# Choosing two of eight experts by rank over all pairs, beside the exponential, in an eight-core transformer kernel

**Trace summary.** The page is one execution under the profiler, slowest core; times in us unless marked ns, Lnnn a source line. Parts: engine busy times, 40 slices in busy tenths (PEclk is TensorE's granted clock), DMA queues, the critical chain, the costliest instruction groups (busy, mean ns, idle before and its releaser), DMA issues.

```text
span 1602.3 us, 22120 instructions; the slowest of 8 cores (1591.9 to 1602.3 us)
## 1 busy us (share of the span) xinstructions
PE 1415.1 (88%) x7206; PEld 884.7 (55%) x7206; DVE 1136.8 (71%) x1707; ACT 982.3 (61%) x1788; POOL 802.2 (50%) x634
## 2 busy tenths in 40 slices
PE   3699999878899999899899999889999999975975
PEld 2455455445566665565555665565555665643545
DVE  4587776558869767587869766578869866756745
ACT  4258677878665765458565755548555765544853
POOL 5314000053776985145666975244566975223861
PEclk9679999889999999899999999899999999987997
DMA  3745303042423202573413202464323201634202
GB/s 92 123 97 117 72 1 64 18 109 57 108 62 80 46 1 60 136 176 87 91 41 81 54 1 57 129 169 105 73 54 86 54 1 45 151 108 93 54 1 60
DMA packets 97601, 120.72 MB, mean 75 GB/s; under 512 B 22776, under 2 KB 65184, under 8 KB 97488
## 3 DMA queue, kind: packets, MB, share of 16 engines
q1 hardware_dynamic: 97232, 119.24, 32.3%
q10 hardware_dynamic: 256, 0.07, 0.0%
HBM read 47.70 MB, written 2.33 MB: 31 GB/s over the span
## 4 chain that ended last, share of the span: by engine, by line
PE 56%; DVE 11%; DMA 8%; ACT 7%; SPq 6%; POOL 6%; issue 5%; ACTq 0%; DVEq 0%; POOLq 0%
PE psA L2150 9%; PE psA L2099 6%; PE psA L2130 6%; PE psA L2131 5%; PE psA L1901 4%; PE psA L2211 4%; PE psA L1919 3%; POOL xw L1498 3%; PE psA L1930 3%; PE psA L2047 3%; PE psA L2048 3%; PE psA L2049 3%; DMA rbp<-rab 3%; DVE mxp L2471 2%; DMA qs<-qs 2%
## 5 line engine op out<-in xcount | busy, mean ns | idle before, releaser
L1498 POOL TENSOR_TENSOR xw<-xw,prob 128x512 f32<-128x512 f32 x284 | 368.8, 1299 | 59.9 <-ACT prob L1708 24.4
L1708 ACT ACTIVATE prob<-psA 128x512 f32<-128x512 f32 x480 | 269.7, 595 | 184.4 <-PE psA L2131 151.7
L2150 PE MATMUL psA<-prob,vv 128*64 128x256 f32 x1920 | 252.0, 389 | 3.1 <-DVE inner L2589 2.8
L2429 DVE RECIPROCAL rden<-psA 128x256 f32<-128x256 f32 x104 | 182.4, 1754 | 82.7 <-PE psA L2165 80.5
L2471 DVE TENSOR_REDUCE mxp<-psA 128x1 f32<-128x512 f32 (+2 forms) x356 | 215.4, 665 | 26.5 <-PE psA L2099 25.7
L2099 PE MATMUL psA<-ks,qs 128*128 128x512 f32 (+3 forms) x624 | 197.7, 399 | 34.6 <-ACT psA L1721 25.8
L2130 PE MATMUL psA<-qs,ks 128*128 128x512 f32 x480 | 215.8, 450 | 11.3 <-ACT psA L1734 4.8
L1721 ACT ACTIVATE psA<-maskq 128x512 f32<-128x512 bf16 (+1 forms) x288 | 156.9, 562 | 76.9 <-DVE mxp L2471 46.8
L2131 PE MATMUL psA<-qs,ks 128*128 128x512 f32 x480 | 191.6, 399 | 0.0
L2376 DVE TENSOR_REDUCE mxp<-psA 128x1 f32<-128x1024 f32 x128 | 152.1, 1220 | 46.7 <-PE psA L1901 46.6
L1498 POOL TENSOR_TENSOR xw<-prob 128x512 f32<-128x512 f32 x92 | 119.3, 1298 | 130.8 <-ACT prob L1708 100.5
(11 more groups left out here) (215 smaller groups left out, 2411.4 us busy)
## 6 DMA issues: line engine op xcount, KB each, us to landing
qs<-qt SPq DMA_DIRECT2D x96, 256.0 KB, 4.3
rbp<-rab SPq DMA_DIRECT2D x112, 192.0 KB, 3.6
spread<-routing_weights SPq DMA_DIRECT2D x48, 256.0 KB, 3.8
est<-in_L_ffn_wg SPq DMA_DIRECT2D x56, 128.0 KB, 2.3
est<-in_L_ffn_wu SPq DMA_DIRECT2D x56, 128.0 KB, 2.7
ed<-in_L_ffn_wd SPq DMA_DIRECT2D x56, 128.0 KB, 2.9
qs<-qs SPq DMA_DIRECT2D x24, 256.0 KB, 4.9
qst<-thi SPq DMA_DIRECT2D x32, 128.0 KB, 3.3
```

The lines of the kernel that those rows point to most:

```text
L1498: g.tensor_tensor(total, before, prob[:, x % PLACES, :], ALU.add).then_inc(s_su, 1)
L1708: act(prob[:, x % PLACES, :], psS[:, x % 2, :], ACT.Exp, scale=float(HD) ** -0.5).then_inc(s_ex, 1)
L2150: ins = mm(psO[T % 2][c * HD:(c + 1) * HD, 0:2 * P], vv[:, kt, g * HD:(g + 1) * HD], prob[:, x % PLACES, c * 2 * P:(c + 1) * 2 * P], start ...
L2429: vec.reciprocal(rden[:, T % 2, :], psO[T % 2][:, 2 * P:4 * P]).then_inc(s_rd, 1)
```

**Starting point.**

| | us |
|---|---|
| timed runs | 1608.02, 1604.81, 1718.77 |
| median | 1608.02 |
| the profiled execution | 1604.16 |
| its span, slowest core (3) | 1602.3 |
| spans of the eight cores | 1591.9 to 1602.3 |

**Task.**

```
def _moe(x, wr, wg, wu, wd):
    logits = x @ wr                                   # 8 per token
    probs = softmax(logits, axis=-1)
    topv, topi = top_k(probs, 2)
    topv = topv / sum(topv)
    comb = sum(one_hot(topi, 8) * topv[..., None], axis=-2)
    out = zeros_like(x)
    for e in range(8):
        h = silu(x @ wg[e]) * (x @ wu[e])
        out = out + comb[..., e:e + 1] * (h @ wd[e])
    return out
```

**Patch.** The choice is made by counting. For each token and each pair of experts (e, f), the difference of logit f and logit e is formed; the count of f whose logit is larger, or equal with a lower index, is the rank of e; the experts with rank under 2 keep their exponentials, which are divided by their sum. This needs no exponential up to the last steps, so five steps form a new stage `Gr` that follows `Ga` and runs beside `Ge`; four steps are left in `Gb`. In all 12 steps stand where there were 19. Six tiles of `rt` become two; the logits, the ranks, the kept values and the 256 differences of a row lie in the logits' own PSUM bank, at columns 64, 96, 128 and 160 on; `own` is a second copy of the logits, in SBUF; `tie` is a new SBUF tile. A table `earlier` (15 small memsets at the start) takes the place of `order` (8). The bank is now free for the second half's transposes after the last step of the first half's routing, not after the first. In the planner `Gb` costs 850 and `Gr` 1700 where `Gb` was 4200, `Gb` is no more in `PORT`, and leads, slacks and the cost of a turn of the array are other numbers, so all queues of the four layers are drawn anew.

```diff
-         ("vector", "Wb"): 3100, ("vector", "Gb"): 4200, ("sync", "Aw"): 6300, ("land", "Aw"): 3700, ("sync", "Ew"): 1300, ("land", "B"): 3300}
+         ("vector", "Wb"): 3100, ("vector", "Gr"): 1700, ("vector", "Gb"): 850, ("sync", "Aw"): 6300, ("land", "Aw"): 3700, ("sync", "Ew"): 1300, ("land", "B"): 3300}
...
-PORT = ("K", "Gb", "Wb", "R", "Zb", "X", "Nb", "Zr")
-NETWORK_SLACK = {"tensor": 130, "scalar": 370, "vector": 220, "gpsimd": 1830, "sync": 20}
-NETWORK_LEAD = {("tensor", "D"): -600, ("tensor", "G"): 77700, ("tensor", "Gt"): -2300, ("tensor", "J"): -1200, ("tensor", "M"): 800,
...
-NETWORK_TURNING = 2630
+PORT = ("K", "Wb", "R", "Zb", "X", "Nb", "Zr")
+NETWORK_SLACK = {"tensor": 150, "scalar": 370, "vector": 170, "gpsimd": 440, "sync": 210}
+NETWORK_LEAD = {("tensor", "D"): -900, ("tensor", "O"): -1200, ("tensor", "P"): -7400, ("tensor", "S"): -1000, ("tensor", "V"): -100,
...
+NETWORK_TURNING = 4360
...
-        stage("vector", ("Gb", g), 2800, ("scalar", ("Ge", g)), ("tensor", ("Gt", g - 1)) if g else None)
+        stage("vector", ("Gr", g), 1500, ("vector", ("Ga", g)))
+        stage("vector", ("Gb", g), 800, ("scalar", ("Ge", g)), ("vector", ("Gr", g)), ("tensor", ("Gt", g - 1)) if g else None)
...
-        return turned(q) if z == 0 else [("vector", ("Ga", g))] if z == 1 else [("scalar", ("Gc", g))]
+        return turned(q) if z == 0 else [("vector", ("Gb", g))] if z == 1 else [("scalar", ("Gc", g))]
...
             for e in range(E):
-                g.memset(order[:, e:e + 1], float(E - e)).then_inc(s_cs2, 1)
+                g.memset(earlier[:, e, e:E], 0.0).then_inc(s_cs2, 1)
+                if e:
+                    g.memset(earlier[:, e, 0:e], 1.0).then_inc(s_cs2, 1)
...
                 elif z == 1:
-                    t_.wait_ge(s_rv, N_ROUTE * g + 1)
+                    t_.wait_ge(s_rv, N_ROUTE * (g + 1))
...
                     elif k == 3:
-                        ins = vec.tensor_reduce(one(0), r2[:, 0, :, :], AX.X, ALU.max)
+                        ins = vec.tensor_reduce(own, both, AX.X, ALU.add)
                     elif k == 4:
-                        ins = vec.tensor_tensor(r2[:, 1, :, :], r2[:, 0, :, :], each(0), ALU.is_equal)
+                        ins = vec.tensor_tensor(ahead.rearrange("p t (e f) -> p t e f", e=E), logit.unsqueeze(2).broadcast_to([P, n, E, E]),
+                                                own.unsqueeze(3).broadcast_to([P, n, E, E]), ALU.subtract)
                     elif k == 5:
-                        ins = vec.tensor_tensor(r2[:, 2, :, :], r2[:, 1, :, :], first_of, ALU.mult)
+                        ins = vec.scalar_tensor_tensor(out=tied, in0=ahead, scalar=0.0, in1=earlier_of, op0=ALU.is_equal, op1=ALU.mult)
                     elif k == 6:
-                        ins = vec.tensor_reduce(one(1), r2[:, 2, :, :], AX.X, ALU.max)
+                        ins = vec.scalar_tensor_tensor(out=ahead, in0=ahead, scalar=0.0, in1=tied, op0=ALU.is_gt, op1=ALU.add)
                     elif k == 7:
-                        ins = vec.tensor_tensor(r2[:, 1, :, :], r2[:, 2, :, :], each(1), ALU.is_equal)
+                        ins = vec.tensor_reduce(rank, ahead.rearrange("p t (e f) -> p t e f", e=E), AX.X, ALU.add)
                     elif k == 8:
-                        ins = vec.scalar_tensor_tensor(out=r2[:, 3, :, :], in0=r2[:, 1, :, :], scalar=-2.0, in1=r2[:, 0, :, :],
-                                                       op0=ALU.mult, op1=ALU.add)
+                        ins = vec.scalar_tensor_tensor(out=kept, in0=rank, scalar=float(TOP), in1=power, op0=ALU.is_lt, op1=ALU.mult)
                     elif k == 9:
-                        ins = vec.tensor_reduce(one(2), r2[:, 3, :, :], AX.X, ALU.max)
+                        ins = vec.tensor_reduce(one(1), kept, AX.X, ALU.add)
                     elif k == 10:
-                        ins = vec.tensor_tensor(r2[:, 4, :, :], r2[:, 3, :, :], each(2), ALU.is_equal)
...
+                        ins = vec.reciprocal(one(2), one(1))
                     else:
-                        ins = vec.tensor_tensor(comb[:, 0:n, :], r2[:, 5, :, :], each(3), ALU.mult)
+                        ins = vec.tensor_tensor(comb[:, 0:n, :], kept, each(2), ALU.mult)
...
-                    route(g, range(3))
+                    route(g, range(N_LOGITS))
+                elif what == "Gr":
+                    route(i[0], range(N_LOGITS, N_RANKS))
...
-                    route(g, range(3, N_ROUTE))
+                    route(g, range(N_RANKS, N_ROUTE))
```

More of the change, by code:

```diff
@@ L33 @@
 L, NH, NKV, HD, FF, E = 4, 16, 4, 64, 256, 8
+TOP = 2
 GQ = NH // NKV
@@ L920, in program @@
         ones64 = sb("ones64", [P, HD])
-        order = sb("order", [P, E])
+        earlier = sb("earlier", [P, E, E])
         wrs = sb("wrs", [P, E])
@@ L1036, in program @@
         wrow = sb("wrow", [E, CH], where=second)
-        rt = sb("rt", [P, 6, TPC, E], where=second)
-        r1 = sb("r1", [P, 4, TPC], where=second)
+        rt = sb("rt", [P, 2, TPC, E], where=second)
+        tie = sb("tie", [P, TPC * E, E], where=second)
+        r1 = sb("r1", [P, 3, TPC], where=second)
         comb = sb("comb", [P, TPC, E], where=second)
@@ L1095, in program @@
         s_yd, s_yc, s_yt, s_yx = sem("down2_in_psum"), sem("experts_copied"), sem("experts_turned"), sem("experts_added")
-        N_ROUTE = 19
-        N_CS2 = 2 + E + 1 + 4
+        N_ROUTE, N_LOGITS, N_RANKS = 12, 3, 8
+        N_CS2 = 2 + (2 * E - 1) + 1 + 4
         TURNED1 = scaled(4, 1) + 1
@@ L2487, in route, with plane @@
                 n = width(l) // P
-                r2 = rt[:, :, 0:n, :]
-                lg = r2[:, 4, :, :]
-                first_of = order[:, :].unsqueeze(1).broadcast_to([P, n, E])
+                z = banks[z_bank(3 * b + 1)]
+                def plane(x, size):
+                    return z[:, x:x + n * size]
+                both = plane(0, 2 * E).rearrange("p (t a e) -> p t e a", t=n, a=2)
+                logit, rank, kept = [plane(x, E).rearrange("p (t e) -> p t e", t=n) for x in (64, 96, 128)]
+                ahead = plane(160, E * E).rearrange("p (t f) -> p t f", t=n)
+                tied = tie[:, 0:n * E, :].rearrange("p (t e) f -> p t (e f)", t=n)
+                earlier_of = earlier[:, :, :].rearrange("p e f -> p (e f)").unsqueeze(1).broadcast_to([P, n, E * E])
+                power, own = rt[:, 0, 0:n, :], rt[:, 1, 0:n, :]
                 def one(x):
@@ L2501, in route @@
                     if k == 0:
-                        z = banks[z_bank(3 * b + 1)]
-                        ins = vec.tensor_reduce(lg, z[:, 0:n * 2 * E].rearrange("p (t a e) -> p t e a", t=n, a=2), AX.X, ALU.add)
+                        ins = vec.tensor_reduce(logit, both, AX.X, ALU.add)
                     elif k == 1:
-                        ins = vec.tensor_reduce(one(0), lg, AX.X, ALU.max)
+                        ins = vec.tensor_reduce(one(0), logit, AX.X, ALU.max)
                     elif k == 2:
-                        ins = vec.tensor_tensor(r2[:, 0, :, :], lg, each(0), ALU.subtract)
+                        ins = vec.tensor_tensor(power, logit, each(0), ALU.subtract)
@@ L2521, in route @@
                     elif k == 9:
-                        ins = vec.tensor_reduce(one(2), r2[:, 3, :, :], AX.X, ALU.max)
+                        ins = vec.tensor_reduce(one(1), kept, AX.X, ALU.add)
                     elif k == 10:
-                        ins = vec.tensor_tensor(r2[:, 4, :, :], r2[:, 3, :, :], each(2), ALU.is_equal)
-                    elif k == 11:
-                        ins = vec.tensor_tensor(r2[:, 2, :, :], r2[:, 4, :, :], first_of, ALU.mult)
-                    elif k == 12:
-                        ins = vec.tensor_reduce(one(1), r2[:, 2, :, :], AX.X, ALU.max)
-                    elif k == 13:
-                        ins = vec.tensor_tensor(r2[:, 4, :, :], r2[:, 2, :, :], each(1), ALU.is_equal)
-                    elif k == 14:
-                        ins = vec.tensor_tensor(r2[:, 5, :, :], r2[:, 1, :, :], r2[:, 4, :, :], ALU.add)
-                    elif k == 15:
-                        ins = vec.tensor_tensor(r2[:, 5, :, :], r2[:, 5, :, :], r2[:, 0, :, :], ALU.mult)
-                    elif k == 16:
-                        ins = vec.tensor_tensor(one(3), one(0), one(2), ALU.add)
-                    elif k == 17:
-                        ins = vec.reciprocal(one(3), one(3))
```

18 lines of the change are left out of this document (7 added, 11 removed).

**Outcome.** The kernel now needs 1.6% less time.

| | before | after |
|---|---|---|
| median of the timed runs, us | 1606.4 | 1579.05 (1576.1 to 1581.29) |
| ratio, 95% interval | | 0.9843 [0.9826, 0.9859] |
| span of the slowest core, us | 1602.3 | 1579.5 |

The change makes the kernel 1.6% faster, some 25 us. The forecast was 1590; 1579 lies in its range, but 11 us under it. (Some timed runs of most kernels lie far above the rest, as the 1718.77 of before; they are left out of every ratio.)

What follows compares the result with a forecast made beforehand. TensorE, busy 88% of the span, was taken as the bound, standing 14.5 us for `comb`. Terms 9.7 + 2.6 + 0 + 2.0 + 0 = 14.3 us off 1604.2 gave 1589.9, put at 1590; range 1575 to 1606.

Steps and rivals of the forecast that it cites:

- (1) First routings: First routing of layers 0 to 2: choice in 4.1 us, TensorE's idle 9.7 us gone, clock gives back 2.6.
- the stalls and the clock: Behind the first choices of layers 0 to 2: 9.7 us of TensorE idleness removed, 2.6 us from the granted clock.
- (2) Second routings at 0: Second routing of layers 0 to 2: taken at 0, bounds 0 and 2.2 us, as the next item waited for ScalarE.
- (3) Last layer: Last layer's routing, with nothing beside it: 5.2 us become 3.0; gain taken at 2.0 us, bounds 0.2 and 2.2.
- L1370 should come up before those loads: SyncE's queue, last layer: the weights' write goes ahead of three weight loads; if not, the gain is 0.2 us.
- (4) Edits at nothing: Seven more memsets at the start and later-freed buffers for the second half's transposes: claimed to cost nothing.
- (5) Orders remade: Network queues drawn anew, judged by TensorE's idle time at layer seams: taken at 0, 10 us possible either way.
- Orders gain at the seams: Rival: new queues win 10 us more at the layer seams, giving 1580; chance 0.16.
- The gain is given back: Rival: TensorE waits elsewhere, the clock still falls, loads stay ahead of L1370; 4.5 us gained, 1600; chance 0.20.
- Steps held in PSUM: Rival: GpSimd also holds steps with PSUM and one SBUF input; choice takes 8 us, giving 1594; chance 0.04.
- slower orders: Rival: new queues put a head's projection or rope behind expert work at a seam; 20 us lost, 1610; chance 0.12.
- signs of being wrong: Seams' idle time moving by over 10 us, or TensorE's idle time only changing its releaser.

Runs made afterwards that it cites:

- the route alone: New counting routing in the queues of the kernel before, with Gr put just ahead of Gb in VectorE's queue; ratio to before 0.9907.
- both tile experiments: Kernel before with four of its six tiles moved to PSUM, ratio 0.9893; kernel after with its tiles moved to SBUF, ratio 0.9964.

**Why the prediction was right, and where it was wrong.**

**(1) First routings.** Right in mechanism and in size. The choice was worked out at 4.1 us and took 3.8; the pair steps were put at 0.43, 0.48, 0.48 and 0.42 and took 0.43, 0.42, 0.43 and 0.43, as no scalar_tensor_tensor out of PSUM cost more than a plain add. The 9.7 us of standing are gone and the clock behind them is 1.00. Removed stalls, clock and last layer were put at 14.3 us together; the route alone brought 14.9 (11.5 to 18.3). The last layer's way from logits to the first gate product gave 0.4 of that (11.1 us against 11.5). So some 14.5 are left for the stalls and the clock, which had 12.3, a figure that the interval still holds. From the logits of the first half to its last expert sum it is 4.2 us less in layer 0 and 5.2 in layer 1 (59.7 and 60.2 before, 55.5 and 55.0 with the route alone), where the sum of stall and clock had 4.1 each. Holding by GpSimd, on which the argument rested, is shown by both tile experiments, and by the kernel before itself: its steps of 32 columns with two SBUF inputs took 191 to 196 ns in all 188 cases, over the eight cores, in which no GpSimd instruction ran beside them, and up to 1226 ns in the 244 others. Of TensorE's 14.5 us for `comb`, 0.4 is left.

The rule of the Trainium skill weighed ahead (VectorE: DVE Perf Modes, section The TRN2 errata) would have had each PSUM step an estimated 65 ns longer. The measured steps of 256 columns out of PSUM took 424 to 432 ns, against 420 for the reduction out of SBUF: 4 to 12 ns. The row decides; the rule's price did not appear here. The other rule of the Trainium skill (SBUF — State Buffer, Who interferes with whom), that a VectorE instruction with at most one SBUF input does not contend with GpSimd, is borne out: 0.43 against 1.12 to 1.40 us in the same instruction.

**(2) Second routings at 0.** Right in the old queues: the second choices of layers 0 and 1 went from 6.5 to 3.8 us and the seams stayed (79.7 and 79.8, 79.4 and 81.1). In the new queues it seems to pay: with second choices of 4.7 and 5.5 us, TensorE stood there for `comb` too, and the seams are 4.1 and 2.4 us longer than in the kernel after. The term was right for the queues in which it was read, and not for those that came with the change.

**(3) Last layer, 2.0 taken, 0.2 to 2.2 bounds.** Wrong. The choice did become 2.1 us shorter, but the step "L1370 should come up before those loads" failed: the loads stayed in front. What the prediction gave for that case is what came: it would have let the write go 6.1 us behind the first step of the choice (1569.4 less 1563.31), and it went 6.15 us behind it, a gain of 0.14 for the 0.2 told. The way from logits to the first gate product is 11.6 us (3.1 and 8.54) where it had been 11.5 (5.21 and 6.28), so 0.1 us worse, just below the lower bound. Of the 2.26 us that were lost behind `comb`, 1.97 lie before the issue of the write; the write itself took no longer (2.1 us, median over the cores, in both). Moving the write ahead of the loads was not enough, as the spread then stood behind them; `Gc`, `Gd` and two `B` together bring that way down by 3.0 us, which the ratio, 0.9831, does not yet set apart from the kernel after.

**(4) Edits at nothing.** Nothing against them: layer 0's first activation (L1540, L1541 after) begins at 272.3 us where it began at 273.3, medians over cores, and no wait for `z_vacant` stands among those of TensorE. They were not tried alone.

**(5) Orders remade, taken at 0, bounds 10 either way.** This is the term that missed. The orders are worth 0.0042 to 0.0064 on top of the route, that is 7 to 10 us (0.9907 less 0.9865 or 0.9843; with both intervals 2 to 14), the most of the 11 us between forecast and result. They are gained at the seams, 3.7 us in layer 0 and 5.8 in layer 1 against the route alone, and partly given back behind them. The reason given for 0 was that idle time there is bound to transfers. Idle time is only the smaller part of what moved. TensorE runs the same 258 matmuls from the first half's last expert sum to the second's. Its busy time there went from 67.1 to 65.0 us in layer 0 and from 67.1 to 64.7 in layer 1, at a granted clock of 0.95 where it was 0.92 and 0.91; its idle time went from 11.7 to 10.3 and from 12.3 to 10.0 (medians over the cores, route alone and after). The prediction had counted the clock behind the stalls alone and not at the seams.

What in the new orders brings this stays open. It is not the place of the transposes: in the second routings logits and transpose stand at the same places in TensorE's order in both plans, 4.24 us apart, and in the first ones only the logits come later, while the transpose itself starts at 604.6 and 604.3 us. Nor do the rope's transfers at the seam of layer 0 get shorter: the slowest took 10.0 us in the route alone and 5.4 in the kernel after on core 4, but the medians over the cores are 6.2 and 7.0. What the runs do show is that most of the gain stays without SyncE's new queue and much of it goes with a longer second choice. And the term does not stand by itself: with the old choice the same orders cost 5.6 us, and with nineteen steps in PSUM they cost 12 us (0.9967 against 0.9893).

**The rivals.** *Orders gain at the seams* (1580, 0.16) comes nearest, in place and in size; that the time lands within 1 us of it is partly luck, as the last layer gave nothing of its 2.0 and the stalls and the clock some 2 more than their share. *The gain is given back* happened in the last layer only. *Steps held in PSUM* is excluded, and so is *slower orders* for the change as a whole, though the new queues with the old route are slower than before. Of the signs of being wrong neither came: the idle time in the three seam windows moved by under 2 us, and TensorE's whole idle time fell by 11.6 us (187.2 to 175.6 on the slowest core), so the 14.1 us that it no longer waits for `comb` did not just change their releaser.

**What to carry to other kernels.**

When an engine's steps are stretched by another engine's traffic, look at where each step's inputs lie before counting steps: moving tiles to PSUM took 4 us of 10 without a step removed. An order drawn by a planner holds for the durations that it was told; a remade order and a shortened stage have to be priced together, with the new distance between the stage and what waits for it. A slice of time that moves without a visible wait may have moved by the clock, so compare busy time and granted clock there, and not idle time alone. And a shorter stage in front of a transfer paid here only when the copy, the write and the read behind it were all moved ahead of what shares their queues.

**What the runs showed of the hardware that was not expected.**

A scalar_tensor_tensor over 256 columns with one input in PSUM took 424 to 432 ns, the same as a plain add, where 484 had been read from one of 256 columns (that one, of another form, took 483 here too). Steps of as few as 4 columns with both inputs in SBUF were stretched beside GpSimd's adds, 0.49 us where the next, with one input, took 0.18. And where three weight loads of 128 KB each were issued just ahead of the 8 KB write of the routing weights, it took 2.1 us to the issue of the spread in the median of the eight cores, before and after (1.8 to 3.7 on single cores); where the write and the first spreads went ahead of the loads, it took 1.4 on every core.
